# Second layer of a two-layer transformer block on one core: the expert rows are gathered plainly into two buffers and added by VectorE, and the order of work is rewritten

## The chip, the cores and the metric

The kernel runs on one core of a Trainium2 chip. The metric is the device time of one execution in microseconds, the median of several runs. Five engines work side by side, each through its own list of instructions in order: PE (TensorE, the matrix engine), DVE (VectorE), ACT (ScalarE), POOL (GpSimd) and SP (SyncE, which here only issues transfers). They meet at semaphores. TensorE runs at one of two clock levels, 1.2 or 2.4 GHz; the profile gives the granted clock as a share of the higher one.

## What is computed

The input is 4096 tokens of 128 numbers in float32. Cut to what matters:

```
x  = x + attention0(norm(x)) + ffn0(norm(x))   # layer 0: two 16-head attentions, then per token
                                               # the 4 best of 32 experts, relu(x2 @ key) @ value, summed
xn = norm(x)                                   # layer 1
x  = x + attn1(xn)                             # one head, silu(xn @ Wqk), erf-shaped weights, causal
       + xn + routed(norm(xn)) + shared(norm(xn))   # 1 of 8 gated experts, and a shared one
```

The sum over the four expert rows of a token in layer 0 (`moe_out`) is what the change touches first. The second is the `xn` that layer 1's second branch adds back (`return hidden_states + moe_out`).

## The kernel before

The 4096 tokens are eight *rounds* of 512 tokens (`T`), each four tiles (`TT`) of 128 tokens. The program has four parts, one after the other: the attentions of layer 0 for all rounds; layer 0's experts, which sort the 16,384 token-and-expert rows by expert and write the results to a scratch tensor in HBM, `ys0`; layer 1's dense work (attention, shared expert, router) for the eight rounds, called *the layer-1 stage* here; and layer 1's routed experts with the output.

In the layer-1 stage the running sum of all tokens, `acc_all`, lies in SBUF. For each round POOL first fetches the four expert rows of every token from `ys0`: 16 indirect transfers (step `gather`, L677), one for each of 4 tiles and 4 chosen experts (`TOPK`), each moving 128 rows of 512 bytes picked by the indices in `slots0`. Each transfer adds its rows onto `acc_all` while it writes (`compute_op=ALU.add`), so the four transfers of one tile wait for each other through `gathered[t]`. DVE then normalises the round (`stats`, L1562 to L1575; `xn1` and `z1`, L1306), PE transposes and multiplies, ACT applies the nonlinear functions, DVE picks each token's expert (`top1`) and works out its place in the sorted rows (`rank`), and POOL scatters the router's copy of the tokens, `xes`, to HBM (step `scatter`, 4 indirect transfers for a round, L690). Each row of `xes` carries the token's number in its last four columns, which POOL writes (step `ids`, L683). The attention weights of a round go through four long DVE instructions of 1280 elements a partition (`lap1` to `lap4`, L1660 to L1671) behind ACT's long ones (`abs`, `ln`, `ext`, `s1`, `s2`, `sq`, `ex2`). `resid` (L1674) adds the normed input to `acc_all`, and `fin` (L1677) adds the finished attention and shared expert.

What sets the order on each engine is a table written out by hand, `LAYER1`: for each engine a list of steps with a time. `layer1_steps` puts round r's step at `PERIOD1 * r + time` and sorts, which mixes the steps of neighbouring rounds. The numbers decide the order alone; the chip does not wait for them.

Reading help: `yg_used`, `gathered`, `rows1_ready`, `xes_ready`, `scattered1` and `resid_done` are semaphores; `acc` is the PSUM bank in which the shared expert (`down`) and the attention (`attv`) of a round add up, `pair`, `misc` and the rings are other banks.

Of the kernel before, what the change touches and what calls it, by code (L numbers as in the profile page):

```python
# [6 lines left out]
ALU = mybir.AluOpType  # L7
# [48 lines left out]
def attention_steps(rounds):  # L56
# [44 lines left out]
    for g in range(GROUPS * rounds):  # L101
# [8 lines left out]
        for t in range(TT):  # L110
# [7 lines left out]
PERIOD1 = 26  # L118
LAYER1 = {
    "PE": (("xn1T", 3.6), ("xfT", 5.5), ("qk", 8.7), ("v1l", 9.9), ("router", 11.1), ("sim", 15.9), ("gate0", 18.1),  # L120
           ("xeT", 19.3), ("simb", 20.2), ("rank", 21.2), ("gate1", 21.9), ("up0", 23.1), ("vs", 24.3), ("up1", 25.0),
           ("down", 32.1), ("attv", 38.7), ("fin", 43.2)),
# [6 lines left out]
    "POOL": tuple(("gather", -27 + 1.5 * n) for n in range(TT * TOPK))  # L129
            + (("ids", 16.7),) + tuple(("scatter", 23 + 1.6 * n) for n in range(TT)),  # L130
# [19 lines left out]
def build(nc, io, out):  # L150
# [17 lines left out]
    with ctx:  # L168
# [62 lines left out]
        spare = sb("spare", [P, 1])  # L231
        pool_spare = sb("pool_spare", [P, 1])
# [8 lines left out]
         place1_i, tail1_i, count1, biasl, w_l1, rows1, slots1, choice1, slot1f, tokens1, apart1,  # L241
# [35 lines left out]
             ("slots1", [P, TT], I32), ("choice1", [P, TT], F32), ("slot1f", [P, TT], F32), ("tokens1", [P, TILES1], I32), ("apart1", [P, 4], F32)],  # L277
# [66 lines left out]
        ids_ready = sem("ids_ready")  # L344
# [10 lines left out]
        gathered = [sem(f"gathered{t}") for t in range(TT)]  # L355
# [214 lines left out]
        def _(pool):  # L570
# [11 lines left out]

            pool.memset(neghalf[:, :], -0.5).then_inc(pool_prep, 1)
# [85 lines left out]
            for what, r, n in order1["POOL"]:  # L669
                if what == "gather":  # L670
                    t, k = n % TT, n // TT
# [30 lines left out]
        def _(act):  # L702
# [202 lines left out]
        def _(pe):  # L905
# [224 lines left out]
            for what, r, n in order1["PE"]:  # L1130
# [140 lines left out]
        def _(dve):  # L1271
# [500 lines left out]
```

## Time and profile before

| | |
|---|---|
| median of 3 runs | 2284.73 us (2282.28 to 2287.87) |
| the profiled execution, its own time | 2285.16 us |
| its span (first to last instruction) | 2283.4 us |
| until POOL's first gather | 1839.67 us |
| layer-1 stage, first gather to the last `fin` | 333.11 us |
| layer 1's routed experts and output | 110.6 us |
| mean granted clock of TensorE | 0.926 |

The profiled execution's time is 1.8 us above its span, and 0.4 us above the median. In the profile, a line number is the line of the kernel; "out<-in" names the tiles written and read; what stands in brackets is how long the engine had been idle before the instruction, and who ended that. "issue" there is time in which it waited for nothing that the profile shows.

### The profile page before, as it was taken

Reading aid. Unit: us, or ns where it says so; the run is one execution under the profiler, and the core shown is the slowest. Engines: PE = TensorE matmul, PEld = TensorE weight load, DVE = VectorE, ACT = ScalarE, POOL = GpSimd, SP = SyncE. Lnnn points to the kernel's source line nnn. Section 1 sums busy time; section 2 is a strip of 40 time slices with the busy share of each in tenths; the row PEclk is TensorE's granted clock in tenths of the full one; section 3 lists DMA queues with packets and bytes.
Section 4 is the critical chain, followed back from the end, with each engine's and each line's share of the span. In section 5 each row is a group of like instructions: output and inputs, shape, how many; then the busy total and the mean of one; then the engine's idle time right before and its main releaser. Section 6 shows DMA issues by size and latency. Waiting matters only on the chain.

```text
span 2283.4 us, 29080 instructions
## 1 busy us (share of the span) xinstructions
PE 1868.7 (82%) x9502; PEld 1236.0 (54%) x9502; DVE 1336.1 (59%) x2792; ACT 1126.2 (49%) x1956; POOL 1016.5 (45%) x1122
## 2 busy tenths in 40 slices
PE   5999999999999989999999999899925924535474
PEld 2765566566556656655665666576515922323243
DVE  5566756766685666567566756756512434646543
ACT  1455555555555555555554555555512416656621
POOL 4332444335254433534452444435132468888324
PEclk9999999999999999999999999999967967767787
DMA  1000000000000000000000000000216732222123
GB/s 45 1 1 5 1 13 8 5 5 12 9 1 10 10 5 3 13 10 1 8 12 6 3 10 8 1 6 12 76 46 197 210 67 36 34 36 35 19 73 105
DMA packets 104047, 66.11 MB, mean 29 GB/s; under 512 B 11405, under 2 KB 98202, under 8 KB 103898
## 3 DMA queue, kind: packets, MB, share of 16 engines
q1 hardware_dynamic: 71866, 39.11, 6.2%
q0 software_dynamic: 24832, 21.58, 4.8%
q10 hardware_dynamic: 7200, 3.54, 0.6%
q8 instruction: 79, 1.29, 0.3%
q14 instruction: 70, 0.57, 0.1%
HBM read 35.67 MB, written 28.53 MB: 28 GB/s over the span
## 4 chain that ended last, share of the span: by engine, by line
PE 59%; DVE 14%; POOL 13%; issue 6%; SPq 4%; ACT 2%; DMA 2%; POOLq 1%; ACTq 0%; DVEq 0%
PE ring L988 10%; PE acc L1028 9%; POOL acc_all L677 9%; PE ring L1011 7%; PE ring L1016 5%; PE ring L1015 5%; PE ring L1017 5%; DVE negmax L1436 4%; PE ring L991 3%; DVE rot_a L1427 2%; DVE rot_b L1428 2%; PE misc L926 2%; SPq L508 1%; POOL xs L690 1%; PE misc L933 1%
## 5 line engine op out<-in xcount | busy, mean ns | idle before, releaser
L1436 DVE TENSOR_REDUCE negmax<-ring 128x1 f32<-128x512 f32 x1024 | 694.2, 688 | 442.1 <-PE ring L988 253.4
L744 ACT ACTIVATE probs<-ring 128x512 f32<-128x512 f32 x1024 | 603.9, 597 | 605.7 <-PE ring L1017 406.3
L988 PE MATMUL ring<-kmask,qrep 96*128 96x512 f32 x1024 | 454.5, 444 | 73.4 <-DVE negmax L1436 71.6
L1011 PE MATMUL ring<-qrep,kmask 128*128 128x512 f32 x1024 | 414.3, 405 | 9.8 <-ACT probs L744 9.4
L988 PEld LDWEIGHTS ring<-kmask,qrep 96*128 96x128 f32 x1024 | 192.8, 188 | 284.4 <-DVE negmax L1436 153.0
L626 POOL TENSOR_TENSOR rot_a<-rot_a,rot_b 128x512 f32<-128x512 f32 x128 | 163.3, 1276 | 212.6 <-DVE rot_b L1428 212.2
L1028 PE MATMUL acc<-probs,vext 128*9 128x512 f32 x2048 | 249.5, 605 | 0.1
L581 POOL TENSOR_TENSOR pool_spare<-neghalf 128x1 f32<-128x1 f32 x64 | 12.3, 193 | 515.4 <-ACT krep L737 513.1
L677 POOL DMA_INDIRECT acc_all<-ys,slots x128 | 215.3, 1682 | 45.7 <-issue 37.4
L1011 PEld LDWEIGHTS ring<-qrep,kmask 128*128 128x128 f32 x1024 | 194.6, 190 | 65.1 <-ACT qrep L753 14.6
L631 POOL TENSOR_TENSOR u_lo<-rot_a,u_hi 128x512 fp32r<-128x512 f32 x128 | 165.5, 1293 | 98.0 <-ACT u_hi L749 98.0
L991 PE MATMUL ring<-pos_hi,u_hi 128*128 128x512 f32 x512 | 203.4, 397 | 0.0
L1016 PE MATMUL ring<-u_hi,pos_lo 128*128 128x512 f32 x512 | 202.5, 395 | 0.0
L1015 PE MATMUL ring<-u_hi,pos_hi 128*128 128x512 f32 x512 | 202.2, 395 | 0.0
L1017 PE MATMUL ring<-u_lo,pos_hi 128*128 128x512 f32 x512 | 201.0, 393 | 0.0
L649 POOL DMA_INDIRECT xs<-xk,slots x128 | 128.0, 1000 | 110.9 <-ACT xk L776 72.5
L620 POOL TENSOR_SCALAR kmask<-krep,headmask 128x512 fp32r<-128x512 f32 x256 | 172.7, 688 | 0.0
L1135 PE MATMUL pair<-ident,xn 128*128 128x128 f32 x32 | 8.9, 432 | 158.5 <-DVE xn L1306 158.5
L749 ACT ACTIVATE u_hi<-rot_a 128x512 fp32r<-128x512 f32 x128 | 80.6, 630 | 101.9 <-POOL rot_a L626 101.9
L1028 PEld LDWEIGHTS acc<-probs,vext 128*9 128x9 f32 x2048 | 43.8, 90 | 129.5 <-issue 113.1
L1017 PEld LDWEIGHTS ring<-u_lo,pos_hi 128*128 128x128 f32 x512 | 96.2, 188 | 23.3
L1016 PEld LDWEIGHTS ring<-u_hi,pos_lo 128*128 128x128 f32 x512 | 96.2, 188 | 22.5
(302 smaller groups left out, 2804.2 us busy)
## 6 DMA issues: line engine op xcount, KB each, us to landing
ys<-y_tm SPq DMA_DIRECT2D x40, 256.0 KB, 2.7
zin<-xs SPq DMA_DIRECT2D x120, 64.0 KB, 2.2
zin<-xs SPq DMA_DIRECT2D x40, 66.0 KB, 1.9
zin<-xs ACTq DMA_DIRECT2D x40, 64.0 KB, 2.3
xs<-zeros SPq DMA_DIRECT2D x33, 64.0 KB, 1.5
x_in<-in_x SPq DMA_DIRECT2D x8, 256.0 KB, 2.8
xs<-xk,slots POOLq DMA_INDIRECT x128, 2.3
acc_all<-ys,slots POOLq DMA_INDIRECT x128, 3.3
```

The source lines that it names most:

```text
L620: ins = pool.tensor_scalar(kmask[:, HG * (g % 3) + h, :], krep[:, :], headmask[:, h:h + 1], 1.0, ALU.mult, ALU.mult)
L631: pool.tensor_tensor(u_lo[:, u_of(g), n, :], rot_a[:, k % 2, :], u_hi[:, u_of(g), n, :].bitcast(F32), ALU.subtract).then_inc(ulo_ready, 1)
L677: pool.indirect_dma_start(acc_all[:, r, t, :], None, ys0, bass.IndirectOffsetOnAxis(slots0[:, r, c:c + 1], 0), compute_op=ALU.add).then_in ...
L744: act.activation(probs[:, i % NPROB, :], ring2[:, i % 2, :], ACT.Exp, scale=float(HD) ** -0.5).then_inc(ring2_free, 1)
L988: ins = pe.matmul(ring1[:, r % 2, :], qrep[0:96, g % 3, t * P:(t + 1) * P], kmask[0:96, HG * (g % 3) + h, :], start=True, stop=not rel(g))
L991: ins = pe.matmul(ring1[:, r % 2, :], u_hi[:, u_of(g), h, t * P:(t + 1) * P], pos_hi[:, :], start=False, stop=True)
L1011: ins = pe.matmul(ring2[:, r % 2, :], kmask[:, HG * (g % 3) + h, at_keys], qrep[:, g % 3, :], start=True, stop=not rel(g))
L1015: pe.matmul(ring2[:, r % 2, :], pos_hi[:, at_keys], u_hi[:, u, h, :], start=False, stop=False)
L1016: pe.matmul(ring2[:, r % 2, :], pos_lo[:, at_keys], u_hi[:, u, h, :], start=False, stop=False)
L1017: ins = pe.matmul(ring2[:, r % 2, :], pos_hi[:, at_keys], u_lo[:, u, h, :], start=False, stop=True)
L1028: ins = pe.matmul(acc[32 * h:32 * h + HD + 1, :], vext[:, KIND[g % GROUPS], n, HG * HEADS_OF[g % GROUPS] + h, :], probs[:, (g * 16 + HG * ...
L1436: dve.tensor_reduce(negmax[:, g % 2, t, h:h + 1], ring1[:, r % 2, :], AX.X, ALU.max, negate=True).then_inc(ring1_free, 1)
```

## The change

In the layer-1 stage:

- The gathers no longer add. They write plainly into a new tile `yg` with two halves, one for even and one for odd rounds; within a round, transfer (k, t) goes to its own place, so the transfers wait only for the half to be free (`yg_used`).
- DVE adds them onto `acc_all`: the first three of the four experts in a new step `adds` (three instructions over the whole round), the fourth at the head of `stats`.
- The normed input is no longer added by DVE (`resid` on DVE is gone). PE multiplies `xn1T` with the identity matrix into `acc`, as a new step `resid` ahead of `down`; ACT's next `xn1T` waits for that (`resid_done`).
- The token numbers are written by DVE inside `rank` from a table made once at the start (`ids_first`); POOL's `ids` step is gone.
- All four lists of `LAYER1` have new times, and with them new orders.

The diff, cut to its core (declarations left out; of the table the lists of DVE and POOL):

```diff
-PERIOD1 = 26
+PERIOD1 = 27
...
-    "DVE": (("stats", 0), ("xn1", 2.4), ("z1", 4.2), ("top1", 12.7), ("v1l", 15.8), ("sim", 18.9), ("scx", 20.1),
...
+    "DVE": (("adds", -5), ("stats", 0), ("xn1", 4.6), ("z1", 5.7), ("v1l", 14.3), ("top1", 15), ("sim", 19.3),
...
-    "POOL": tuple(("gather", -27 + 1.5 * n) for n in range(TT * TOPK))
-            + (("ids", 16.7),) + tuple(("scatter", 23 + 1.6 * n) for n in range(TT)),
+    "POOL": tuple(("gather", at) for at in (-32.3, -31, -29.7, -28.4, -25.2, -23.9, -21.3, -18.7, -17.4, -14.8, -13.5,
+                                            -12.3, -11, -9.7, -8.4, -7.1))
+            + tuple(("scatter", at) for at in (26.7, 30.6, 33.1, 37)),
...
                 if what == "gather":
-                    t, k = n % TT, n // TT
+                    b, t, k = r % 2, n % TT, n // TT
                     c = t * TOPK + k
                     if n == 0:
                         pool.wait_ge(slots_ready, r + 1)
-                    if r or k:
-                        pool.wait_ge(gathered[t], 16 * (TOPK * r + k))
+                        if r >= 2:
+                            pool.wait_ge(yg_used, r - 1)
                     pool.indirect_dma_start(
-                        acc_all[:, r, t, :], None, ys0, bass.IndirectOffsetOnAxis(slots0[:, r, c:c + 1], 0),
-                        compute_op=ALU.add).then_inc(gathered[t], 16)
-                elif what == "ids":
-                    if r:
-                        pool.wait_ge(scattered1, r * TT * 16)
-                    pool.iota(xes[:, :, P:ROW1].bitcast(I32), [[P, TT], [0, ROW1 - P]], base=T * r, channel_multiplier=1)\
-                        .then_inc(ids_ready, 1)
+                        yg[:, b, k, t, :], None, ys0, bass.IndirectOffsetOnAxis(slots0[:, r, c:c + 1], 0),
+                        ).then_inc(gathered[b][k // 3], 16)
                 elif what == "scatter":
                     if n == 0:
-                        pool.wait_ge(ids_ready, r + 1)
                         pool.wait_ge(rows1_ready, r + 1)
                         pool.wait_ge(xes_ready, r + 1)
...
                 if what == "xn1T":
                     act.wait_ge(side1_full, SIDE1[what, r, 0] + 1)
+                    if r:
+                        act.wait_ge(resid_done, r)
...
-                elif what == "down":
+                elif what == "resid":
+                    pe.wait_ge(side1_free, SIDE1["xn1T", r, 0] + 1)
                     if r:
                         pe.wait_ge(o1_ready, r)
+                    pe.matmul(acc[:, :], ident[:, :], xn1T[:, :], start=True, stop=False).then_inc(resid_done, 1)
+                elif what == "down":
...
-                if what == "stats":
-                    for t in range(TT):
-                        dve.wait_ge(gathered[t], 16 * TOPK * (r + 1))
+                b = r % 2
+                if what == "adds":
+                    dve.wait_ge(gathered[b][0], 16 * 3 * TT * (r // 2 + 1))
+                    for k in range(3):
+                        after(dve.tensor_tensor(acc_all[:, r, :, :], acc_all[:, r, :, :], yg[:, b, k, :, :], ALU.add))
+                elif what == "stats":
+                    dve.wait_ge(gathered[b][1], 16 * TT * (r // 2 + 1))
+                    dve.tensor_tensor(acc_all[:, r, :, :], acc_all[:, r, :, :], yg[:, b, 3, :, :], ALU.add)\
+                        .then_inc(yg_used, 1)
+                    dve.wait_ge(yg_used, r + 1)
                     norm_twice(acc_all[:, r, :, :])
...
                     if r:
                         dve.wait_ge(scattered1, r * TT * 16)
+                    dve.tensor_scalar(xes[:, :, P:ROW1].bitcast(I32), ids_first[:, :, :], float(T * r), None, ALU.add)
                     dve.tensor_copy(slots1[:, :], slot1f[:, :]).then_inc(rows1_ready, 1)
...
-                elif what == "resid":
-                    dve.wait_ge(xn1_ready, r + 1)
-                    after(dve.tensor_tensor(acc_all[:, r, :, :], acc_all[:, r, :, :], xn1[:, r % 2, :, :], ALU.add))
```

How the lists move. POOL at the head of the layer-1 stage, before (gathers are "acc_all<-ys", scatters "xs<-xes"):

```order
L677 DMA acc_all<-ys,slots_72 128x128 x28
L683 IOTA xes 128x4x4
L677 DMA acc_all<-ys,slots_72 128x128 x4
L690 DMA xs<-xes,slots_184 33920x132 x2
L677 DMA acc_all<-ys,slots_72 128x128
L690 DMA xs<-xes,slots_184 33920x132
L677 DMA acc_all<-ys,slots_72 128x128
L690 DMA xs<-xes,slots_184 33920x132
L677 DMA acc_all<-ys,slots_72 128x128 x10
```

and now (gathers are "yg<-ys"):

```order
L682 DMA yg<-ys,slots_72 128x128 x36
L689 DMA xs<-xes,slots_185 33920x132
L682 DMA yg<-ys,slots_72 128x128 x2
L689 DMA xs<-xes,slots_185 33920x132
L682 DMA yg<-ys,slots_72 128x128
L689 DMA xs<-xes,slots_185 33920x132
L682 DMA yg<-ys,slots_72 128x128 x2
L689 DMA xs<-xes,slots_185 33920x132
L682 DMA yg<-ys,slots_72 128x128 x11
```

Before, the first scatter of round 0 stood behind the 32 gathers of rounds 0 and 1; now it stands behind 36, four of them round 2's. A period still holds 16 gathers and 4 scatters; the iota is gone.

DVE in the middle of the stage, from the last part of one round's work to the next `stats`, before:

```order
L1677 TENSOR_TENSOR acc_all<-acc_all,pair 128x512
L1642 SCALAR_TENSOR_TENSOR lz<-ring,biasl 128x512
L1642 SCALAR_TENSOR_TENSOR lz<-ring,biasl 128x384
L1624 TENSOR_SCALAR sc_166<-sc_166 128x4
L1625 RECIPROCAL sc_166<-sc_166 128x4
L1642 SCALAR_TENSOR_TENSOR lz<-ring,biasl 128x256
L1642 SCALAR_TENSOR_TENSOR lz<-ring,biasl 128x128
L1628 TENSOR_TENSOR base_165<-misc,room 128x32
L1631 TENSOR_TENSOR base_165<-base_165,mask_164 128x32
L1632 TENSOR_REDUCE slot1f<-base_165 128x4
L1635 CAST slots_184<-slot1f 128x4
L1647 TENSOR_SCALAR sgn<-lz 128x1280
```

and now:

```order
L1635 TENSOR_SCALAR sc_167<-sc_167 128x4
L1636 RECIPROCAL sc_167<-sc_167 128x4
L1587 TENSOR_TENSOR acc_all<-acc_all,yg 128x512 x3
L1654 SCALAR_TENSOR_TENSOR lz<-ring,biasl 128x256
L1654 SCALAR_TENSOR_TENSOR lz<-ring,biasl 128x128
L1659 TENSOR_SCALAR sgn<-lz 128x1280
L1639 TENSOR_TENSOR base_166<-misc,room 128x32
L1642 TENSOR_TENSOR base_166<-base_166,mask_165 128x32
L1643 TENSOR_REDUCE slot1f<-base_166 128x4
L1646 TENSOR_SCALAR xes<-ids_first 128x4x4
L1647 CAST slots_185<-slot1f 128x4
L1590 TENSOR_TENSOR acc_all<-acc_all,yg 128x512
```

The three adds of the next round now stand between this round's `scx` (sc) and its `simb` (the two smaller lz), `sgn` and `rank`, and the fourth add ends the list ahead of the statistics. The resid add is gone (it stood just ahead of the first row of before).

ACT around `xn1T`, before:

```order
L863 ACTIVATE ls_148<-lt,cols 128x1280
L867 ACTIVATE ls_149<-lt,cols 128x1280
L816 ACTIVATE xn1T<-pair 128x512
L871 ACTIVATE lp<-lz 128x1280
L874 ACTIVATE lp<-lp,cols 128x1280
L819 ACTIVATE xfT<-misc,cols 128x512
```

and now:

```order
L864 ACTIVATE ls_149<-lt,cols 128x1280
L817 ACTIVATE xn1T<-pair 128x512
L868 ACTIVATE ls_150<-lt,cols 128x1280
L872 ACTIVATE lp<-lz 128x1280
L875 ACTIVATE lp<-lp,cols 128x1280
L820 ACTIVATE xfT<-misc,cols 128x512
```

The long step `s2` (the second ls) now stands behind the next round's `xn1T` instead of ahead of it.

## Rows read from the trace of the kernel before

**Rows 1.** Busy time by engine in stretches: before, in, after the stage; one period

```profile
core 0: us, PE busy (x) PEld busy (x) DVE busy (x) ACT busy (x) POOL busy (x), PEclk, DMA share, GB/s
...
1839.67:2172.78 333.11, 148.47 (x596) 90.34 (x596) 175.80 (x586) 185.24 (x241) 248.78 (x168) 0.70 0.23 32
...
1939.28:1976.86 37.58, 17.63 (x74) 10.96 (x74) 20.55 (x71) 22.98 (x30) 31.62 (x22) 0.73 0.26 36
```

**Rows 2.** Groups of instructions, five periods from 1903 to 2090.8 us

```profile
L677 POOL DMA_INDIRECT acc_all<-ys,slots x81 | 138.8, 1714 | 24.0 <-issue 23.7 <-DMA acc_all<-ys,slots 0.3
L690 POOL DMA_INDIRECT xs<-xes,slots x20 | 20.1, 1004 | 6.1 <-issue 6.1
...
L867 ACT ACTIVATE ls<-lt,cols 128x1280 f32<-128x1280 f32 x5 | 6.7, 1345 | 0.0
...
L1674 DVE TENSOR_TENSOR acc_all<-acc_all,xn 128x512 f32<-128x512 f32 x5 | 3.4, 681 | 0.0
```

**Rows 3.** Who waited for whom in the same five periods (us in total, times, longest)

```profile
PE pair L1135 <- DVE xn L1306: 89.9, 5, 18.6
DVE stat L1562 <- DMA acc_all<-ys,slots: 75.1, 5, 15.1
ACT xn1T L816 <- PE pair L1135: 57.9, 5, 12.1
...
ACT o L884 <- PE acc L1212: 11.6, 5, 2.4
```

**Rows 4.** Time line: POOL's first gathers, and two of those beside the table's making

```profile
1839.67 1.63 POOL L677 DMA_INDIRECT acc_all<-ys,slots  x1 [8.00 <-DMA ys<-y_tm]
1841.60 1.55 POOL L677 DMA_INDIRECT acc_all<-ys,slots  x1 [0.30 <-issue]
...
1847.14 1.71 POOL L677 DMA_INDIRECT acc_all<-ys,slots  x1 [0.30 <-issue]
...
1851.04 1.82 POOL L677 DMA_INDIRECT acc_all<-ys,slots  x1 [0.30 <-issue]
```

**Rows 5.** Time line: first `stats` of rounds 0, 1, 2 and 7, last `fin`

```profile
1871.64 0.87 DVE L1562 BATCH_NORM_STATS2 stat<-acc_all 128x6 f32<-128x128 f32 x4 [14.99 <-DMA acc_all<-ys,slots]
...
1901.68 0.87 DVE L1562 BATCH_NORM_STATS2 stat<-acc_all 128x6 f32<-128x128 f32 x4 [12.63 <-DMA acc_all<-ys,slots]
...
1939.28 0.90 DVE L1562 BATCH_NORM_STATS2 stat<-acc_all 128x6 f32<-128x128 f32 x4 [15.02 <-DMA acc_all<-ys,slots]
...
2127.34 0.87 DVE L1562 BATCH_NORM_STATS2 stat<-acc_all 128x6 f32<-128x128 f32 x4 [14.53 <-DMA acc_all<-ys,slots]
...
2172.09 0.69 DVE L1677 TENSOR_TENSOR acc_all<-acc_all,pair 128x512 f32<-128x512 f32 x1 [6.14 <-PE pair L1219]
```

**Rows 6.** POOL's plain indirect transfers, whole span: layer 0's scatter, the routed rows' scatter

```profile
L649 POOL DMA_INDIRECT xs<-xk,slots x128 | 128.0, 1000 | 110.9 <-ACT xk L776 72.5 <-issue 37.4
...
L697 POOL DMA_INDIRECT ys<-y_tm,tokens x40 | 38.7, 969 | 70.9 <-DVE y_tm L1710 61.1 <-issue 9.8
```

**Rows 7.** The page on POOL's transfers: count, us from issue to landing

```profile
xs<-xk,slots POOLq DMA_INDIRECT x128, 2.3
acc_all<-ys,slots POOLq DMA_INDIRECT x128, 3.3
```

**Rows 8.** Time line: gathers beside DVE's long instructions of `lap1` to `lap4`

```profile
1946.50 1.48 DVE L1660 SCALAR_TENSOR_TENSOR la<-ls,lt 128x1280 f32<-128x1280 f32 x1
1946.68 2.74 POOL L677 DMA_INDIRECT acc_all<-ys,slots  x1 [0.30 <-issue]
...
1949.68 1.56 DVE L1668 TENSOR_TENSOR la<-la,lp 128x1280 f32<-128x1280 f32 x1
1949.72 1.57 POOL L677 DMA_INDIRECT acc_all<-ys,slots  x1 [0.30 <-issue]
...
1951.28 1.49 DVE L1671 SCALAR_TENSOR_TENSOR la<-la,sgn 128x1280 f32<-128x1280 f32 x1
1951.60 2.59 POOL L677 DMA_INDIRECT acc_all<-ys,slots  x1 [0.31 <-issue]
```

**Rows 9.** Time line: the end of DVE's work in that period

```profile
1959.37 0.18 DVE L1625 RECIPROCAL sc<-sc 128x4 f32<-128x4 f32 x1
...
1960.85 0.98 DVE L1647 TENSOR_SCALAR sgn<-lz 128x1280 f32<-128x1280 f32 x1
```

More of the change, by code:

```diff
@@ L114, in attention_steps @@
     return [step for slot in sorted(slots) for step in slots[slot]]
-PERIOD1 = 26
+PERIOD1 = 27
 LAYER1 = {
-    "PE": (("xn1T", 3.6), ("xfT", 5.5), ("qk", 8.7), ("v1l", 9.9), ("router", 11.1), ("sim", 15.9), ("gate0", 18.1),
-           ("xeT", 19.3), ("simb", 20.2), ("rank", 21.2), ("gate1", 21.9), ("up0", 23.1), ("vs", 24.3), ("up1", 25.0),
-           ("down", 32.1), ("attv", 38.7), ("fin", 43.2)),
[6 rows of a table removed]
-    "POOL": tuple(("gather", -27 + 1.5 * n) for n in range(TT * TOPK))
-            + (("ids", 16.7),) + tuple(("scatter", 23 + 1.6 * n) for n in range(TT)),
+    "PE": (("xn1T", 5.8), ("xfT", 7), ("qk", 7.8), ("v1l", 11.7), ("router", 13.1), ("sim", 17.7), ("gate0", 20),
+           ("simb", 21.3), ("xeT", 22.4), ("rank", 23.2), ("gate1", 23.9), ("vs", 25.1), ("up0", 25.9), ("resid", 27.2),
+           ("up1", 28.5), ("down", 35.7), ("attv", 41), ("fin", 45.8)),
+    "DVE": (("adds", -5), ("stats", 0), ("xn1", 4.6), ("z1", 5.7), ("v1l", 14.3), ("top1", 15), ("sim", 19.3),
+            ("scx", 21.2), ("simb", 23.7), ("sgn", 24.7), ("rank", 25.5), ("up0", 33.4), ("up1", 34.1), ("lap1", 34.8),
[4 rows of a table added]
+    "POOL": tuple(("gather", at) for at in (-32.3, -31, -29.7, -28.4, -25.2, -23.9, -21.3, -18.7, -17.4, -14.8, -13.5,
+                                            -12.3, -11, -9.7, -8.4, -7.1))
+            + tuple(("scatter", at) for at in (26.7, 30.6, 33.1, 37)),
 }
@@ L231, in build @@
         spare = sb("spare", [P, 1])
+        ids_first = sb("ids_first", [P, TT, ROW1 - P], I32)
         pool_spare = sb("pool_spare", [P, 1])
@@ L240, in build @@
          mask1, base1, sc1, cvec, zin1, xinT1, sg1, hm1, hmT1, y1_tm, ends1, past1, width1, expert1_i,
-         place1_i, tail1_i, count1, biasl, w_l1, rows1, slots1, choice1, slot1f, tokens1, apart1,
+         place1_i, tail1_i, count1, biasl, w_l1, rows1, slots1, choice1, slot1f, tokens1, apart1, yg,
          _, prep_t, prep_e, onehot, relc, shift, _, yk) = region(
@@ L276, in build @@
              ("count1", [E1, 32], F32), ("biasl", [P, T], F32), ("w_l1", [P, 2, P], F32), ("rows1", [P, 1, P], F32),
-             ("slots1", [P, TT], I32), ("choice1", [P, TT], F32), ("slot1f", [P, TT], F32), ("tokens1", [P, TILES1], I32), ("apart1", [P, 4], F32)],
+             ("slots1", [P, TT], I32), ("choice1", [P, TT], F32), ("slot1f", [P, TT], F32), ("tokens1", [P, TILES1], I32), ("apart1", [P, 4], F32),
+             ("yg", [P, 2, TOPK, TT, P], F32)],
             [("bias_place", [P, LAP_PLACE], F32), ("prep_t", [P, T + P], F32), ("prep_e", [P, T + P], F32),
@@ L343, in build @@
         slots_ready = sem("slots_ready")
-        ids_ready = sem("ids_ready")
+        yg_used = sem("yg_used")
+        resid_done = sem("resid_done")
         zin_full = [sem(f"zin_full{i}") for i in range(4)]
@@ L354, in build @@
         y_ready = sem("y_ready")
-        gathered = [sem(f"gathered{t}") for t in range(TT)]
+        gathered = [[sem(f"gathered{b}{i}") for i in range(2)] for b in range(2)]
         z1_ready = sem("z1_ready")
@@ L581, in settle @@
                 pool.tensor_tensor(pool_spare[:, :], neghalf[:, 0:1], neghalf[:, 0:1], ALU.add)
+            pool.iota(ids_first[:, :, :], [[P, TT], [0, ROW1 - P]], base=0, channel_multiplier=1)
             pool.memset(neghalf[:, :], -0.5).then_inc(pool_prep, 1)
@@ L1200, in _ @@
                     ins.then_inc(side1_full, 1)
-                elif what == "down":
+                elif what == "resid":
+                    pe.wait_ge(side1_free, SIDE1["xn1T", r, 0] + 1)
                     if r:
                         pe.wait_ge(o1_ready, r)
+                    pe.matmul(acc[:, :], ident[:, :], xn1T[:, :], start=True, stop=False).then_inc(resid_done, 1)
+                elif what == "down":
                     for a in range(2):
                         pe.wait_ge(ups_free, up_turn(r, 4 + a) + 1)
-                        ins = pe.matmul(acc[:, :], down_w[:, E1, a * P:(a + 1) * P], hm[:, a, :], start=a == 0, stop=False)
+                        ins = pe.matmul(acc[:, :], down_w[:, E1, a * P:(a + 1) * P], hm[:, a, :], start=False, stop=False)
                     ins.then_inc(hm_used, 1)
```

9 rows, old and new, of the table LAYER1 are left out of this document.

## The prediction

> **What bounds the kernel now.** I read the stretches first. The layer-1 stage is 333.11 us of the span, and POOL is busy for 248.78 of them, more than any other engine [rows 1]. One period of the steady part shows why: 37.58 us, in which POOL is busy for 31.62 us in 22 instructions, ACT for 22.98, DVE for 20.55 and PE for 17.63 [rows 1]. POOL's 22 instructions are gathers, scatters and one iota, and between two transfers it idles 0.30 us every time, for nothing but their issue [rows 2]. So POOL has no idle time left: 16 gathers at 1.714 us, 4 scatters at 1.00 and 20 gaps of 0.30 are 27.4 + 4.0 + 6.0 = 37.4 us, the whole period but for 0.2. The list of waits says the same from the other side. DVE waits for the gathers once a period, 15.0 us each (75.1 over five), PE then waits for DVE (18.6 at most) and ACT for PE (12.1) [rows 3]. Everyone stands behind POOL's gathers, so the stage is first gather + 15 more to the first `stats`, then one POOL period a round, then the last round's own chain: `stats` begin at 1871.64, 1901.68, 1939.28 and, for round 7, 2127.34, and the last `fin` is at 2172.09, 44.8 us after that [rows 5].
>
> **The gathers, the term that decides.** Nothing in the trace is a plain gather. The nearest rows are the plain indirect scatters, also 128 rows of 512 bytes by an index each: 1.000 us and 0.969 us [rows 6], and 1.00 for the stage's own [rows 2]. They land 2.3 us after issue, the adding gathers after 3.3 [rows 7]. The adding gathers take 1.55 us undisturbed [rows 4]. The two kinds differ in two things, the direction and the addition. A plain gather is bounded by 0.97 us below and 1.55 above. I take 0.98, because the extra 1.0 us to landing as well as the extra 0.55 us on POOL look like one price, that of the addition, while the direction alone leaves the rows, their number and their size as they are. With its gap it is 1.28 us where it was 1.85.
>
> **Held-up gathers.** The mean of 1.714 is above 1.55 because some gathers are long: one that began 0.18 us after the start of a 1.48 us `lap1` took 2.74 us, one that began 0.32 us after the start of `lap4` took 2.59. Both ended 1.42 to 1.44 us after that DVE instruction did [rows 8]. So a gather that starts beside such a DVE instruction waits until it ends. Over a period that is 16 x (1.714 - 1.55) = 2.6 us. Shorter gathers don't change DVE's instructions, so I keep 2.6.
>
> **One period of POOL after.** 16 x 1.28 + 4 x 1.30 + 2.6 = 20.5 + 5.2 + 2.6 = 28.3 us. The iota costs nothing now (the sum above closes without it), so its removal gives nothing.
>
> **Is anything else longer than 28.3?** DVE works from `stats` at 1939.28 to the end of `sgn` at 1961.83 [rows 5, 9], 22.55 us with its small stalls, then waits. It gains four adds; a two-input add over the round in SBUF is 0.68 us [rows 2], so +2.7; it loses the resid add, -0.68, and gains the token numbers, a small instruction (about 0.2 as an estimate from the 0.18 us one [rows 9]). That is 24.8 us. ACT keeps its 22.98 of work and has 14.4 us of waits a period [rows 3] to give up. PE gains one 512-column product with the identity. It gets 17.63 us to about 19. All three lie under 28.3. The wait that `adds` brings is the closer case, because `simb`, `sgn` and `rank` stand behind it on DVE, and ACT's long row of instructions behind those. In POOL's list 16 transfers stand between the last gather of round r and the twelfth of round r+1, the last one `adds` needs; 16 x 1.3 + 2.6 puts its data about 23 us after `stats` of round r. DVE gets there after 20.3 us (1959.55 less 1939.28) [rows 9], with the fourth add for the resid add. So it waits 2 to 3 us, and has then three adds (2.1), `simb`, `sgn` and `rank` (2.3 us from 1959.55 to 1961.83 [rows 9], with the token numbers about 2.6) before the next `stats`: 4.7 us, where POOL needs four more gathers, 5.1. They fit, narrowly. ACT's waits go down to a few us, but its loop has about 23 us of work in 28.3.
>
> **The sum.** (1) First `stats`: 15 gathers after 1839.67 at 1.28 are 1858.9. Five of the first ones were longer by 0.05 to 0.28 beside DVE's making of the bias table [rows 4], 0.8 together, which I keep; with 2.3 + 0.1 to landing the add starts at 1862.1, 9.5 us earlier than 1871.64. (2) Round 1: 16 gathers, 20.5, and 0.4 for one held up by `sgn`: 1883.0, where 1901.68 was. (3) Rounds 2 to 7: 6 x 28.3 = 169.8: 2052.8, where 2127.34 was [rows 5], so -74.5. (4) The last round's chain: the fourth add +0.7, and ACT's `s2` of 1.35 us [rows 2] now stands between `xn1T` and `xfT`, on the way of the router, of which I take 0.8: +1.5. What comes after the stage is not touched. Sum -73.0 us. The profiled execution took 2285.16, 0.4 above the median of 2284.73; 2285.16 - 73.0 = 2212.2. A part of TensorE's time may fall in the denser stage if its clock rises from the 0.70 granted [rows 1]; it waits there anyway and I give it nothing.
>
> **Rivals.**
> A. *The adds take the port.* DVE's four new adds read two tiles in SBUF. If each holds up a gather for its length, as `lap1` did, a period gains 4 x 0.68 = 2.7 and the first round as much: 28.3 becomes 31.0, and the time 2212 + 7 x 2.7 = 2231. Against it: `lap3` is an addition-like TENSOR_TENSOR with two SBUF inputs, a gather began 0.04 us after it, and took 1.57 us, not held up [rows 8]. The instructions that held one up were SCALAR_TENSOR_TENSOR. The same 2231 comes if the new orders cost DVE and ACT a longer loop of 31 us through the `adds` wait. Chance 0.12.
> The Trainium skill, page "SBUF — State Buffer", section "Who interferes with whom", has it that a DVE instruction with two SBUF inputs contends with a GpSimd instruction that reads SBUF, and that the later one fully blocks; by that rule the time would be that of rival A. The same section infers that TENSOR_TENSOR leaves descriptor writing alone, and the row of `lap3` sides with that.
> B. *The gather costs what it cost.* If the 1.55 us come from gathering and not from adding, the period is 16 x 1.85 + 5.2 + 2.6 = 37.4 against 37.58, the first `stats` gains 1 us of landing and the last chain loses 1.5: 2284, no change. For it speaks only that no plain gather is in the trace; against it that landing and POOL time are both longer for the adding kind. Chance 0.13.
> C. *Slower.* There are 128 gathers, all on POOL's chain, so each 0.1 us on one is 12.8 us. From B's 2284 it takes 0.06 us over 1.55, so a plain gather of 1.61 us, for the time to be 0.3% longer than the median; at 1.70 it is 2303. What could do it is writing 128 rows to a fresh tile whose indices and rows wait on the queue. Against it: it is above the dearest row for less work. Chance 0.04.
> D. The expected change itself has the remaining 0.71.
>
> **How the numbers follow.** A measurement of this kernel tells about 0.3%, 6.9 us, from no change. D's own range is 2202 to 2224: below, held-up gathers at 1.3 in place of 2.6 a period (-10), with DVE's loop of about 27 the floor; above, 0.1 us more on each gather (+12.8). The range for 8 in 10 takes in rival A and a plain gather up to 1.22 us (2212 + 128 x 0.24 = 2243): 2200 to 2243. Left out are B and C, 0.17. Faster by over 0.3%: D and A, 0.83. Within 0.3%: B, 0.13. Slower: C, 0.04.
>
> **What would show each step.** Right: the new gather group (yg<-ys) near 0.98 us undisturbed, with 0.30 idle; landing 2.3; first statistics near 1862.8 after an add at 1862; a period between `stats` of 28.3 in which POOL has no idle time over 0.3; DVE waiting 2 to 3 us at the first of the three adds and hardly at the fourth; `lap` neighbours still the only long gathers. Wrong: gathers of 1.5 us (B, C); gathers held up beside the adds (A); POOL waiting at a scatter for `rank` or `xes`, which means that DVE's or ACT's loop has become the bound; or ACT's `xn1T` waiting for `resid`.

## The result, and the profile after

The changed kernel takes 2209.93 us (median of 4 runs, 2208.01 to 2212.87), the kernel before 2285.78 (2282.28 to 2287.87). The ratio is 0.9671, with a 95% interval of 0.9653 to 0.9689: 3.3% faster, 75.9 us. The prediction was 2212. The profiled execution has a span of 2206.2 us against 2283.4.

The stretches before, in and after the layer-1 stage and one period of it (us; busy time of each engine, with its count of instructions; granted clock of TensorE; DMA), where [rows 1] showed those of before:

```profile
core 0: us, PE busy (x) PEld busy (x) DVE busy (x) ACT busy (x) POOL busy (x), PEclk, DMA share, GB/s
0.00:1842.00 1842.00, 1652.34 (x8534) 1097.76 (x8534) 1117.71 (x2117) 923.36 (x1685) 729.58 (x916) 0.98 0.08 25
1842.00:2096.60 254.60, 168.40 (x612) 99.81 (x612) 194.09 (x618) 186.19 (x241) 169.11 (x160) 0.78 0.14 42
2096.60:2206.20 109.60, 70.63 (x372) 48.72 (x372) 42.56 (x89) 16.95 (x30) 38.29 (x40) 0.81 0.33 93
...
1940.87:1968.40 27.53, 20.01 (x77) 12.24 (x76) 22.97 (x76) 23.14 (x31) 21.43 (x21) 0.81 0.16 49
```

The stage went from 333.11 to 254.60 us, 78.5 less, and a period from 37.58 to 27.53. The first gather came 2.3 us later in this execution (1842.0 against 1839.67) and the part after the stage took 1.0 less, neither of which the change touches: +2.3 - 78.5 - 1.0 = -77.2, the difference of the two spans. POOL's busy time in the period is 21.43 where it was 31.62; ACT's stays at 23.1, and DVE's grew from 20.55 to 22.97.

POOL's two groups of transfers from round 2's `stats` to round 7's (line, count, total and mean busy time, idle before), where [rows 2] showed 1714 and 1004 ns:

```profile
L682 POOL DMA_INDIRECT yg<-ys,slots x79 | 84.9, 1074 | 24.1 <-issue 23.5 <-ACT xes L852 0.6
L689 POOL DMA_INDIRECT xs<-xes,slots x21 | 22.3, 1063 | 7.2 <-issue 6.1 <-DVE slots L1647 1.1
```

And the waits of the same stretch, where [rows 3] had 15.1 us at DVE and 18.6 at PE:

```profile
PE pair L1136 <- DVE xn L1310: 23.9, 5, 5.9
...
DVE acc_all L1587 <- DMA yg<-ys,slots: 5.5, 3, 1.9
ACT xn1T L817 <- PE pair L1136: 5.4, 5, 1.1
...
DVE acc_all L1590 <- DMA yg<-ys,slots: 3.6, 5, 0.7
```

POOL still idles for hardly anything but issue, 0.30 us a transfer (two other waits come to 0.6 and 1.1 us in all), and DVE still waits for its data, but for 0.7 us at the fourth add and up to 1.9 at the first three, where it waited 15. The fourth adds of rounds 0 to 3 and 7 and the last `fin`, from the time line, stand for the steps of the sum, where [rows 5] had the statistics of before:

```profile
1864.28 0.69 DVE L1590 TENSOR_TENSOR acc_all<-acc_all,yg 128x512 f32<-128x512 f32 x1 [2.96 <-DMA yg<-ys,slots]
...
1884.79 0.69 DVE L1590 TENSOR_TENSOR acc_all<-acc_all,yg 128x512 f32<-128x512 f32 x1
...
1913.39 0.71 DVE L1590 TENSOR_TENSOR acc_all<-acc_all,yg 128x512 f32<-128x512 f32 x1 [0.73 <-DMA yg<-ys,slots]
...
1940.87 0.72 DVE L1590 TENSOR_TENSOR acc_all<-acc_all,yg 128x512 f32<-128x512 f32 x1 [0.73 <-DMA yg<-ys,slots]
...
2050.97 0.69 DVE L1590 TENSOR_TENSOR acc_all<-acc_all,yg 128x512 f32<-128x512 f32 x1 [0.70 <-DMA yg<-ys,slots]
...
2095.91 0.69 DVE L1686 TENSOR_TENSOR acc_all<-acc_all,pair 128x512 f32<-128x512 f32 x1 [6.15 <-PE pair L1223]
```

Last, gathers and scatters beside `lap1` to `lap4` in one period, to be held against [rows 8]:

```profile
1948.90 1.48 DVE L1672 SCALAR_TENSOR_TENSOR la<-ls,lt 128x1280 f32<-128x1280 f32 x1
1949.70 1.51 POOL L682 DMA_INDIRECT yg<-ys,slots  x1 [0.30 <-issue]
1950.48 1.49 DVE L1676 SCALAR_TENSOR_TENSOR la<-ls,la 128x1280 f32<-128x1280 f32 x1
1951.52 1.32 POOL L689 DMA_INDIRECT xs<-xes,slots  x1 [0.30 <-issue]
1952.55 1.49 DVE L1680 TENSOR_TENSOR la<-la,lp 128x1280 f32<-128x1280 f32 x1 [0.57 <-ACT lp L875]
1953.14 1.73 POOL L682 DMA_INDIRECT yg<-ys,slots  x1 [0.30 <-issue]
1954.07 1.49 DVE L1683 SCALAR_TENSOR_TENSOR la<-la,sgn 128x1280 f32<-128x1280 f32 x1
1955.18 1.20 POOL L682 DMA_INDIRECT yg<-ys,slots  x1 [0.30 <-issue]
```

An undisturbed plain gather takes 0.947 us (the median of the 128), an undisturbed scatter 0.98. All four transfers here are longer, and each ends 0.82 to 0.87 us after the DVE instruction beside which it began: 1951.21 is `lap1`'s end plus 0.83, 1954.87 is `lap3`'s end, 1954.04, plus 0.83. `lap3` is a TENSOR_TENSOR. That contradicts what the prediction read out of [rows 8].

### The profile page after: what moved, and what is told of

It is laid out like the page before. It is cut to its first block, busy times and chain, and to the rows that moved or that the text cites. A ratio compares the mean times of both kernels' runs of the same rounds, so it can differ in the third digit from the quotient of the medians.

```text
span 2206.2 us, 29129 instructions
## 1 busy us (share of the span) xinstructions
PE 1891.4 (86%) x9518; PEld 1246.3 (56%) x9518; DVE 1354.4 (61%) x2824; ACT 1126.5 (51%) x1956; POOL 937.0 (42%) x1115
## 3 DMA queue, kind: packets, MB, share of 16 engines
q0 software_dynamic: 10496, 21.58, 3.1%
## 4 chain that ended last, share of the span: by engine, by line
PE 61%; DVE 15%; POOL 8%; issue 6%; SPq 4%; ACT 3%; DMA 2%; POOLq 1%; ACTq 0%; DVEq 0%
PE ring L989 10%; PE acc L1029 10%; PE ring L1012 8%; PE ring L1016 5%; PE ring L1017 5%; PE ring L1018 5%; DVE negmax L1440 4%; POOL yg L682 4%; PE ring L992 3%; DVE rot_a L1431 2%; DVE rot_b L1432 2%; PE misc L927 2%; SPq L512 2%; PE misc L934 1%; PE misc L999 1%
## 5 line engine op out<-in xcount | busy, mean ns | idle before, releaser
L682 POOL DMA_INDIRECT yg<-ys,slots x128 | 134.3, 1050 | 47.7 <-issue 38.1
L1016 PEld LDWEIGHTS ring<-u_hi,pos_hi 128*128 128x128 f32 x512 | 97.0, 190 | 20.5
```

The lines of the kernel that those rows point to most:

```text
L682: pool.indirect_dma_start(yg[:, b, k, t, :], None, ys0, bass.IndirectOffsetOnAxis(slots0[:, r, c:c + 1], 0),).then_inc(gathered[b][k // 3] ...
L1016: pe.matmul(ring2[:, r % 2, :], pos_hi[:, at_keys], u_hi[:, u, h, :], start=False, stop=False)
```

## The experiments

Ratios are to the kernel before on the same chip, with their 95% intervals.

**The addition alone.** The kernel before, its gathers writing instead of adding. The result keeps only the last of a token's four expert rows and loses what `acc_all` held.

```diff
-                        compute_op=ALU.add).then_inc(gathered[t], 16)
+                        ).then_inc(gathered[t], 16)
```

> The kernel before with one thing taken away: the gathers no longer add, they write over acc_all. Waits, orders, the resid add on VectorE and the iota on GpSimd stay; the three earlier expert rows and layer 0's sum are lost from the result. Theory P (the addition is what an adding gather costs more): gathers 0.95 us on GpSimd and 2.4 to landing, a period of 16 x 1.25 + 4 x 1.30 + 2.3 held up = 27.5 us, so 10 us less on the first round, 10 on the second and 6 x 10.1 on the rest: 2285.8 - 80 = 2206 us. Rival G (gathering itself, or writing onto a tile that is in use, costs 1.55, and the new tile with two halves is what made it cheap): gathers stay at 1.55, 2285 us.

Measured: 2210.0 us, ratio 0.9668 (0.9651 to 0.9686). Line, count, total and mean, idle before:

```profile
L677 POOL DMA_INDIRECT acc_all<-ys,slots x128 | 137.0, 1071 | 47.3 <-issue 36.6 <-DMA ys<-y_tm 9.6 <-DMA acc_all<-ys,slots 0.9
```

Same destination, same waits, same order; the mean gather falls from 1.682 us ([rows 2] has 1.714 for the steady part) to 1.071, and the time by 75.8 us. So it is the addition that made a gather dear, and neither the direction nor the tile it writes to. The time is 4 us above the 2206 expected. Rival G, and with it the prediction's rival B, are out.

**Plain gathers under the old orders.** The kernel before with `yg`, plain gathers, and all four adds at the head of `stats`.

```diff
-                    for t in range(TT):
-                        dve.wait_ge(gathered[t], 16 * TOPK * (r + 1))
...
+                    dve.wait_ge(gathered[b], 16 * TT * TOPK * (r // 2 + 1))
+                    for k in range(3):
+                        after(dve.tensor_tensor(acc_all[:, r, :, :], acc_all[:, r, :, :], yg[:, b, k, :, :], ALU.add))
+                    dve.tensor_tensor(acc_all[:, r, :, :], acc_all[:, r, :, :], yg[:, b, 3, :, :], ALU.add)\
+                        .then_inc(yg_used, 1)
```

> The kernel before with plain gathers into the two halves of yg and VectorE's four adds, all at the head of stats; every order, the resid add on VectorE and the iota on GpSimd as before. Theory P: GpSimd's period is the same 27.5 us as in the change; VectorE has 22.6 + 2.8 = 25.4 us of work behind the last gather, and GpSimd gets to the first scatter of the round, which needs rank, about as late as rank is done, so at most 1 us a period is lost, and 2 us more in the last round: 2210 to 2220 us. Rival O (the new orders and TensorE's resid are needed for the gain): VectorE's adds ahead of stats make rank late for the scatter, GpSimd waits there for 2 us or more a period, 2228 us or more.

Measured: 2216.96 us, ratio 0.9697 (0.9681 to 0.9714), as theory P expected. All that is new besides the gathers and adds (orders, adds in two parts, TensorE's resid, token numbers on DVE) is together worth 7 us, 0.3%, about what can be told from nothing. The profiles agree: the stage takes 261.3 us here and 254.6 in the change.

**The new orders with adding gathers.** The change, with gathers into `acc_all` and `compute_op=ALU.add` as before and DVE's adds left out.

```diff
-                        yg[:, b, k, t, :], None, ys0, bass.IndirectOffsetOnAxis(slots0[:, r, c:c + 1], 0),
-                        ).then_inc(gathered[b][k // 3], 16)
+                        acc_all[:, r, t, :], None, ys0, bass.IndirectOffsetOnAxis(slots0[:, r, c:c + 1], 0),
+                        compute_op=ALU.add).then_inc(gathered[t], 16)
```

> The change with the adding gathers of before put back and no adds on VectorE; new orders, TensorE's resid and VectorE's token numbers stay. Theory P: GpSimd's period is 16 x 1.85 + 5.2 + 2.6 = 37.4 us again, 2282 to 2288 us. Rival O (the orders bring part of the gain by themselves): the period is under 36.5 us and the time under 2277.

Measured: 2279.74 us, ratio 0.9974 (0.9963 to 0.9985). This lies between the two: 2 us under P's range, 3 above the rival's line. The new orders, with TensorE's resid and DVE's token numbers, do bring 6 us by themselves; that is less than the 6.9 us the prediction called tellable, but the interval leaves out 1. POOL's group goes with it:

```profile
L682 POOL DMA_INDIRECT acc_all<-ys,slots x128 | 205.9, 1609 | 46.7 <-issue 38.7 <-DMA ys<-y_tm 8.0
```

The mean gather is 1.609 instead of 1.682, 128 x 0.073 = 9.3 us less on POOL. The orders moved the gathers against DVE's long instructions, and in the period below fewer are held up. Two that begin just ahead of `lap1` and `lap2` are not held at all:

```profile
1948.63 1.56 POOL L682 DMA_INDIRECT acc_all<-ys,slots  x1 [0.30 <-issue]
1948.98 1.48 DVE L1666 SCALAR_TENSOR_TENSOR la<-ls,lt 128x1280 f32<-128x1280 f32 x1
1950.50 1.54 POOL L682 DMA_INDIRECT acc_all<-ys,slots  x1 [0.30 <-issue]
1950.56 1.49 DVE L1670 SCALAR_TENSOR_TENSOR la<-ls,la 128x1280 f32<-128x1280 f32 x1
```

**The form of the adds.** The change with the adds as SCALAR_TENSOR_TENSOR.

```diff
-after(dve.tensor_tensor(acc_all[:, r, :, :], acc_all[:, r, :, :], yg[:, b, k, :, :], ALU.add))
+after(dve.scalar_tensor_tensor(flat(acc_all[:, r, :, :]), flat(acc_all[:, r, :, :]), 0.0,
+                               flat(yg[:, b, k, :, :]), ALU.add, ALU.add))
...
```

> The change with VectorE's four adds written as SCALAR_TENSOR_TENSOR ((x + 0) + y, same operands in SBUF, same result) in place of TENSOR_TENSOR. Theory F (the form decides: SCALAR_TENSOR_TENSOR holds a gather up until it ends, TENSOR_TENSOR does not): gathers that start beside the adds are held up, 1 to 2.7 us more a period, 7 to 20 us more than the change: 2217 to 2230 us. Rival A (two inputs in SBUF hold a gather up in either form, and the adds already cost that, or none of them does): within 3 us of the change, 2207 to 2213 us.

Measured: 2209.92 us, ratio 0.9667 (0.9651 to 0.9684), no difference from the change. Theory F falls. That left open whether both forms hold a gather up or neither. The last experiments of this list settle it for a long instruction.

**Less and more for POOL.** The change without the fourth expert's gathers (the fourth add reads the third's rows again, so the output lacks the fourth expert), and the change with a seventeenth gather a round.

```diff
+                    if k == 3:
+                        continue
...
```

> The change without the four gathers of the fourth expert in each round; VectorE's fourth add stays and reads the third expert's rows once more. Theory P: GpSimd's period falls to 12 x 1.25 + 4 x 1.28 + 2.3 = 22.4 us, below what the other engines' chain through a round needs, which I put at 25.5 to 26; so 5 us less before each of the first two rounds and 6 x 1.6 after: 2210 - 20 = 2190 us, and GpSimd now waits at the scatter for rank or xes. Rival L (the other engines' loop already takes about 27.5 and GpSimd only looks like the bound): 5 us less at the first round and hardly more, 2202 to 2206 us.

```diff
+                    if n == 13:
...
+                        pool.indirect_dma_start(
+                            zin1[:, b, 0, 0:P], None, ys0, bass.IndirectOffsetOnAxis(slots0[:, r, c:c + 1], 0),
+                            ).then_inc(extra_done, 16)
```

> The change with a seventeenth plain gather in each round, to a tile nobody reads. Theory P: 1.25 us on GpSimd for each of eight rounds, 10 us more, 2220 us. Rival L: GpSimd has room in a period, only the first round pays, at most 3 us more.

Measured: 2190.83 us, ratio 0.9588 (0.9565 to 0.9611), with twelve; 2218.21, ratio 0.9693 (0.9671 to 0.9715), with seventeen. That is 19 less and 8 more than the change, where P had 20 and 10; with seventeen the interval is 5 us either way. POOL is the bound after the change too. With twelve it is not any more: the fourth adds of rounds 1 and 7 stand at 1879.52 and 2030.13, 25.1 us a period (24.5 to 26.2), and POOL now waits for DVE's `rank` at its scatters:

```profile
POOL xs L691 <- DVE slots L1648: 15.1, 6, 4.0
```

So the other engines' loop takes about 25.1 us and the change, with 27.5, stops 2.4 above it.

**Resid back on DVE.**

```diff
-    pe.matmul(acc[:, :], ident[:, :], xn1T[:, :], start=True, stop=False).then_inc(resid_done, 1)
...
+    after(dve.tensor_tensor(acc_all[:, r, :, :], acc_all[:, r, :, :], xn1[:, r % 2, :, :], ALU.add))
```

> The change with resid put back: VectorE adds the normed input (0.68 us, between lap4 and fin), TensorE's identity product and ScalarE's wait for it are gone. Theory P: VectorE waits 1.8 us a period for the adds' data, which hides it: 2207 to 2213 us. Rival R (moving resid to TensorE is part of the gain): 0.7 us a round, 2215 us or more.

Measured: 2208.23 us, ratio 0.9659 (0.9636 to 0.9682), the same as the change. Moving the resid to TensorE gave nothing. DVE had room for its 0.68 us: over five periods it still waits 7.7 us for the data of the first adds, 1.5 a period.

**Short laps.** `lap1` to `lap4` on 8 elements in place of 1280 from round 1 on, so that the attention weights of rounds 1 to 7 are not computed. Cut to `lap1`:

```diff
-dve.scalar_tensor_tensor(la[:, :], ls1[:, :], K1, lt[:, :], ALU.add, ALU.mult).then_inc(lap_used, 1)
+dve.scalar_tensor_tensor(la[:, 0:w], ls1[:, 0:w], K1, lt[:, 0:w], ALU.add, ALU.mult).then_inc(lap_used, 1)
...
```

> The change with VectorE's lap1 to lap4 cut from 1280 elements to 8 from round 1 on (waits and count of instructions kept, the attention weights of rounds 1 to 7 are then not computed). Theory H (a GpSimd transfer that starts beside a VectorE instruction which reads or writes SBUF through the shared port waits until that ends; the laps cost GpSimd 0.56 + 0.34 + 0.79 + 0.25 = 1.9 us a period): periods from round 2 to 7 fall by 1.9, five of them 9.5, and the last round's own chain by 4 x 1.45 = 5.8: 2195 us. Rival N (transfers are long there for another reason): only the last round's 5.8, 2204 us, and the same long transfers.

Measured: 2193.97 us, ratio 0.9602 (0.9578 to 0.9625). From the fourth add of round 3 to that of round 4 it is 25.58 us here (1937.19 and 1962.77) against 27.48 in the change: the 1.9 us that theory H named. The transfers beside the laps are no longer long:

```profile
1945.22 0.17 DVE L1673 SCALAR_TENSOR_TENSOR la<-ls,lt 128x8 f32<-128x8 f32 x1
1946.03 0.96 POOL L682 DMA_INDIRECT yg<-ys,slots  x1 [0.31 <-issue]
1946.31 0.17 DVE L1677 SCALAR_TENSOR_TENSOR la<-ls,la 128x8 f32<-128x8 f32 x1 [0.93 <-ACT ls L868]
1947.29 0.98 POOL L689 DMA_INDIRECT xs<-xes,slots  x1 [0.30 <-issue]
```

The last three ran beside the change itself, whose own time there was 2209.26 us, ratio 0.9665 (0.9646 to 0.9683):

> The change once more, unaltered, as the base for the next three on the same chip: 2208 to 2212 us.

**`lap3` in the other form.**

```diff
-dve.tensor_tensor(la[:, :], la[:, :], lp[:, :], ALU.mult).then_inc(lap_used, 1)
+dve.scalar_tensor_tensor(la[:, :], la[:, :], 0.0, lp[:, :], ALU.add, ALU.mult).then_inc(lap_used, 1)
```

> The change with lap3 as SCALAR_TENSOR_TENSOR ((x + 0) * y) in place of TENSOR_TENSOR. In the change the gather that starts 0.59 us after lap3 takes 1.73 us. Theory H (either form holds a transfer up until it ends): the same 1.73 us and the same time, within 3 us of the change. Theory F (only SCALAR_TENSOR_TENSOR holds up, and that gather is long for another reason): the gather becomes longer by about 0.8 us or a second one is held, 5 us or more on the time.

Measured: 2208.66 us, ratio 0.9665 (0.9645 to 0.9684). The gather begins 0.59 us after `lap3`, as in the change, and takes the same 1.73 us:

```profile
1923.78 1.49 DVE L1680 SCALAR_TENSOR_TENSOR la<-la,lp 128x1280 f32<-128x1280 f32 x1 [0.57 <-ACT lp L875]
1924.37 1.73 POOL L682 DMA_INDIRECT yg<-ys,slots  x1 [0.30 <-issue]
```

The form does not matter. TENSOR_TENSOR holds a gather up just as well.

**Laps in two and in four instructions.**

```diff
+            parts = [slice(i * 10 * P // 2, (i + 1) * 10 * P // 2) for i in range(2)]
...
-                    dve.scalar_tensor_tensor(la[:, :], ls1[:, :], K1, lt[:, :], ALU.add, ALU.mult).then_inc(lap_used, 1)
+                    for c in parts:
+                        ins = dve.scalar_tensor_tensor(la[:, c], ls1[:, c], K1, lt[:, c], ALU.add, ALU.mult)
+                    ins.then_inc(lap_used, 1)
```

> The change with each of lap1 to lap4 as two instructions of 640 elements in place of one of 1280, same work. Theory H: a held transfer now waits only to the end of a half, so the 1.9 us a period behind the laps halve; GpSimd's period 27.5 becomes 26.6, and VectorE pays about 0.06 us for each extra instruction out of a wait of 1.8: 5 us less, 2203 to 2207 us. Rival (whole step holds, or VectorE's extra instructions cost as much): 2208 us or more.

> As the one before with four instructions of 320 elements a step. Theory H: hold-ups of at most 0.4 us each, 1.9 us becomes about 0.6; period 26.2, but VectorE pays 12 x 0.06 us a period and its chain is close: 2200 to 2206 us. Rival (VectorE becomes the bound): no better than with halves.

Measured: 2212.92 us, ratio 0.9666 (0.9644 to 0.9688), and 2207.59, ratio 0.9665 (0.9644 to 0.9686). Neither shows a gain in time, where theory H expected 2203 to 2207 and 2200 to 2206; the intervals are 5 us either way. The profiles are finer. In the profiled execution with halves the first gather came at 1850.47, 9 us later than in the change beside it (1841.25), which has nothing to do with the laps. The stage itself, from the first gather to the end of the last `fin`, takes 255.0 us with halves and 252.2 with quarters, where the change takes 254.6 and 256.2 in its two profiles. A period is 27.3 us with halves and, but for one of 28.0, 26.7 to 26.9 with quarters, where it is 27.5 in the change. Quarters did shorten the period, by 0.7 us where H had 1.3; halves by 0.2 where it had 0.9.

The transfers show why it is less. Pieces of `lap1` hold a transfer up as one instruction would (the pieces are merged in a row):

```profile
1901.46 1.55 DVE L1674 SCALAR_TENSOR_TENSOR la<-ls,lt 128x640 f32<-128x640 f32 x2
1901.71 2.17 POOL L689 DMA_INDIRECT xs<-xes,slots  x1 [0.30 <-issue]
```

This scatter began in the first half, 0.25 us after its start, and ended at 1903.88, 0.87 after the end of the second half. In quarters a scatter that began 0.08 us after the first one took 2.48 us, to 0.87 after the end of the fourth:

```profile
1972.10 1.69 DVE L1674 SCALAR_TENSOR_TENSOR la<-ls,lt 128x320 f32<-128x320 f32 x4
1972.18 2.48 POOL L689 DMA_INDIRECT xs<-xes,slots  x1 [0.31 <-issue]
1973.89 1.70 DVE L1680 SCALAR_TENSOR_TENSOR la<-ls,la 128x320 f32<-128x320 f32 x4
1974.96 1.06 POOL L682 DMA_INDIRECT yg<-ys,slots  x1 [0.30 <-issue]
1975.69 1.70 DVE L1686 TENSOR_TENSOR la<-la,lp 128x320 f32<-128x320 f32 x4
1976.33 1.12 POOL L689 DMA_INDIRECT xs<-xes,slots  x1 [0.30 <-issue]
```

The last four rows show the opposite for `lap2` and `lap3`, whose quarters follow each other as closely. One quarter takes 0.49 us and the next starts 0.40 us after it. The gather began in the third quarter of `lap2` and ended at 1976.02, 0.83 after the end of that quarter (1975.19) and not of the fourth (1975.59). The scatter began in the second quarter of `lap3` and ended 0.86 after the end of that one. It is so every time: in the trace with quarters the 6 transfers that began inside `lap1` were held to the end of its last piece, the 18 that began in an earlier piece of `lap2`, `lap3` or `lap4` to the end of that piece alone. So was one inside the first half of `lap4` in each of five rounds with halves. In a steady period of the trace with quarters the four laps cost POOL 0.77 + 0.14 + 0.18 + 0.06 = 1.15 us in place of 1.9. Why `lap1` differs no run shows; it is the only one of the four that writes a tile it does not read.

No version that I tried beats the change by more than can be told from nothing with the full computation.

## Why the prediction was right, and where it was not

**What bounds the kernel: right.** POOL's transfers bound the stage before and, at a third less time, after it; one transfer more or four fewer a round move the time as a bound must.

**The gather's price: right.** 0.98 us was taken, 0.947 measured. The argument from landing also held: 2.5 us now (2.4 to 3.6), with 2.3 expected and 3.3 before [rows 7].

**The period: right in kind, 0.8 us too long.** The measured terms are 16 x (0.947 + 0.30) + 4 x (0.98 + 0.30) + 2.4 = 27.4 us, against 28.3; the period itself is 27.5. Of the difference, 0.5 is the gather's price, 0.2 the held-up transfers (16 x (1.074 - 0.947) + 4 x (1.063 - 0.98) = 2.4, where 2.6 was kept), 0.1 the scatters. Of the 2.4, the four laps make 1.9. Another 0.3 is a gather of 1.24 us that begins 0.3 us before `sgn`, so `lap` neighbours are not the only long gathers, as the prediction had it; what lengthens that one, although it began first, was not tried. From the fourth add of round 1 to that of round 7 it is 166.2 us (1884.79 to 2050.97; the first of the six periods takes 28.6) where the sum had 169.8.

**The first two rounds: right.** From the first gather to the fourth add of round 0, 22.4 was predicted and 22.3 measured; to that of round 1, 20.9 and 20.5.

**The last round: mis-sized.** +1.5 us was put on its chain. It is 44.94 us from the fourth add to the last `fin` where 44.75 went from `stats` to `fin` before [rows 5]: +0.2. From the add to `lap1` it is 31.96 us against 31.19, +0.77, which is the fourth add and nothing for `s2`: ACT had time for it. After `lap1` it is 0.6 shorter in this execution: TensorE's last attention products took 4.08 us where they took 4.60, with a granted clock of 0.71 over the last 17.6 us against 0.62 over the same end of before. That is not the change's doing as far as the runs show. In the change's second profile the products took 4.61 us at 0.61, and the same chain 45.44 us, from 2051.28 to 2096.72: +0.7, the fourth add. On the whole stage the granted clock is higher than before, 0.78 and 0.79 against 0.70 [rows 1].

**The total: nearer than its terms.** The stage became 78.5 us shorter where the sum had 73.0. Of the 5.5 us, 3.6 lie in rounds 2 to 7, 0.5 in the first two and 1.3 in the last. That the median came out within 2.3 us of 2212 is in part the scatter of the executions: the first gather of this profile came 2.3 us later, and in its second profile the stage is 1.6 us longer.

**DVE's wait at the first adds: partly right.** 2 to 3 us were expected. It is 3.03, 0, 0, 1.79, 1.91 and 1.85 us in rounds 2 to 7. Where it is 0, DVE waited about as long a step earlier, 1.89 us for TensorE's `sim` product at 1960.77, so the slack was where it was expected, behind another wait. POOL waited at a scatter for `rank` once in the steady part, for 1.1 us.

**The step that failed: that the form of `lap3` left a gather "not held up", and with it the ground on which rival A was put down.** The row it rests on [rows 8] has a gather 0.04 us after the start of `lap3`, where POOL evidently still came first; `lap3` itself took 1.56 us there instead of 1.49. The form had nothing to do with it. The trace of before already had a TENSOR_TENSOR with two SBUF inputs that held a gather up, the resid add, once a period; the gather began 0.41 us into it and ended 1.41 us after its end, like those beside `lap1` and `lap4`:

```profile
1955.92 0.68 DVE L1674 TENSOR_TENSOR acc_all<-acc_all,xn 128x512 f32<-128x512 f32 x1
1956.33 1.69 POOL L677 DMA_INDIRECT acc_all<-ys,slots  x1 [0.30 <-issue]
```

In the change's second profile a gather that began 0.06 us after an add, also a TENSOR_TENSOR, took 1.44 us, and one that began 0.02 us after another took 0.94:

```profile
1906.89 2.14 DVE L1587 TENSOR_TENSOR acc_all<-acc_all,yg 128x512 f32<-128x512 f32 x3 [2.99 <-DMA yg<-ys,slots]
1906.95 1.44 POOL L682 DMA_INDIRECT yg<-ys,slots  x1 [0.30 <-issue]
...
1935.05 2.19 DVE L1587 TENSOR_TENSOR acc_all<-acc_all,yg 128x512 f32<-128x512 f32 x3 [1.76 <-DMA yg<-ys,slots]
1935.07 0.94 POOL L682 DMA_INDIRECT yg<-ys,slots  x1 [0.30 <-issue]
```

After the change, and in the experiment with `lap3` in the other form, a gather that begins 0.59 us into it is held to its end in either form, and so is one in the experiment on the new orders (it began 1.19 us into `lap3` and took 1.74). What matters for these is who came first. This is what the Trainium skill has in "SBUF — State Buffer", section "Who interferes with whom": a DVE instruction with two SBUF inputs contends with a GpSimd instruction that reads SBUF, and the one that comes second blocks. The traces agree with it, and not with what the same section infers for TENSOR_TENSOR and descriptor writing.

**Why rival A did not come true all the same.** It charged POOL with the adds' whole length, 2.7 us a period. A transfer waits for what is left of the DVE instruction inside which it starts; but for the gather ahead of `sgn`, one that starts outside is not held. Beside the three adds at 1990.50 one gather began with them and took 0.94, the next took 1.02:

```profile
1990.48 0.94 POOL L682 DMA_INDIRECT yg<-ys,slots  x1 [0.30 <-issue]
1990.50 2.15 DVE L1587 TENSOR_TENSOR acc_all<-acc_all,yg 128x512 f32<-128x512 f32 x3 [1.79 <-DMA yg<-ys,slots]
...
1991.73 1.02 POOL L682 DMA_INDIRECT yg<-ys,slots  x1 [0.31 <-issue]
```

So the adds cost POOL 0.1 to 0.2 us in the steady periods of this trace, and 0.7 to 0.8 in one where a transfer begins early in an add (round 1 here, and at 1906.95 above); not 2.7. The experiment with the adds in the other form has nothing to show in its time for that reason. Its trace does have a gather that began 0.06 us after an add and took 1.45, the same as beside the TENSOR_TENSOR.

**Which part of the change did it.** The plain write alone is worth 75.8 us; DVE's adds cost about 7 under the old orders (2216.96 against 2210.0), and the new orders with what goes with them take those 7 back. That the orders go with fewer held-up transfers is seen for adding gathers only, and there it was read from the trace, not tried by itself; how the 7 us divide between fewer held-up transfers and the split adds was not tried, and TensorE's resid has no part in it.

## What to carry to other kernels

When one engine's list is full, price its instructions one by one: an indirect transfer that adds while it writes took 1.55 us of GpSimd here where the plain one takes 0.95, and VectorE did the four transfers' addition in 0.7 us for 512 tokens at a time. Before concluding from a row that two instructions do not disturb each other, look at which of them began first, and find a second pair with the order turned round. Cutting VectorE's four long instructions into quarters took 0.7 us off a period of 27.5, too little to show in the kernel's time; whether such pieces let a transfer in has to be looked up in the trace for each, since those of `lap1` did not and those of `lap2` to `lap4` did.

## What the runs showed of the hardware that I had not expected

- DVE instructions that follow each other without a semaphore between can hold a GpSimd transfer as one, or let it in at the end of each. Four quarters of `lap1` held a scatter for all their length (2.48 us, its usual time being 0.98); among quarters of `lap2` to `lap4` a transfer was held to the end of one piece, 0.49 us long, and took 1.00 to 1.13.
- A plain gather needs 0.83 us from the end of the DVE instruction that held it, an adding one 1.42 to 1.44 [rows 8]: by their undisturbed times of 0.947 and 1.55 it is held about 0.12 us after its start, in both kinds.
- The software queue's packets over the whole span fell from 24832 to 10496 with the same 21.58 MB: an adding gather of 128 rows counted 144 packets (2160 for 15), a plain transfer 32 (1280 for the 40 of the routed rows).
